# Splitting the expert weights of a transformer block during attention instead of after it, and a plain scatter in place of an adding one

## The edit

Each routed expert is now loaded while attention runs (the first one at the start of the kernel) and split there in seven pieces, two pieces in the first and second turn of four, three in the third, on ScalarE and GpSimd as before. After the third turn's pieces SyncE's queue stores the whole split expert (128 x 4272 float32, 2.19 MB) to DRAM, and when that is done loads the next raw one. After attention GpSimd's queue loads all eight split experts into w_all (2.19 MB each). Eleven shared tiles run ahead of the 39 routed ones and five behind them. A routed result is written by a plain indirect DMA to its own row of a buffer in DRAM, without waiting for the send before; at the end that buffer (two slots of 2048 x 256) is loaded, the two slots are added and the sum is added to x. The attention loop is written out in full, and the values are read in place instead of being copied for each turn. The tables of the attention lie in shared space.

```diff
-EARLY = NBLK
+EARLY = NBLK - 5
...
-ORDER = (0, 8, 7, 6, 5, 4, 3, 2, 1)
+ORDER = (0, 8, 7, 6, 5, 4, 1, 2, 3)
 FIRST_LATE = 6
+
+PIECES = ([(slice(0, P), slice(i * HIDP, (i + 1) * HIDP)) for i in range(2 * KT)]
+          + [(slice(0, HC), slice(UPC + i * E, UPC + (i + 1) * E)) for i in range(NHC)])
...
+    w_parts = nc.dram_tensor("w_parts", (NEXP, P, 2 * WC), f32r).ap()
+    y_rows = nc.dram_tensor("y_rows", (TOPK * TOK, E), f32).ap()
...
+        def shared_block(i):
+            return i if i < EARLY else i - NTILE if i >= EARLY + NTILE else None
...
+        def pieces_in(g):
+
+            k = g // UNROLL + 1
+            return {0: ([0], [1]), 1: ([2], [3]), 2: ([4], [5, 6]), 3: ([], [])}[g % UNROLL], k
...
+            sp.wait_ge(space_set, 1)
+            weights(ORDER[1])
...
+                k = g // UNROLL + 1
+                if u == 2:
+                    sp.wait_ge(w_lo_ready, split_count(k))
+                    sp.dma_start(w_parts[ORDER[k] - 1].bitcast(f32), w_split[:, :, :].bitcast(f32).rearrange("p h n -> p (h n)")).then_inc(w_saved, 16)
+                if u == 3 and k + 1 < EXPERTS:
+                    sp.wait_ge(w_saved, 16 * k)
+                    weights(ORDER[k + 1])
 
             for u in range(UNROLL):
                 turn(0, u, True, False)
-            with sp.Fori(1, GROUPS // UNROLL - 1) as n:
+            for n in range(1, GROUPS // UNROLL - 1):
...
+            for i in range(EARLY - 3):
                 shared_rows(i)
-            for i, e in enumerate(ORDER[FIRST_LATE:]):
-                weights(e)
-                shared_rows(ROWBUFS + i)
-            shared_rows(ROWBUFS + EXPERTS - FIRST_LATE)
             sp.wait_ge(routed, B)
             sp.dma_start(h2_rows[:, 2 * E:RW].rearrange("(n p) k -> p n k", p=P), gk[:, :, :]).then_inc(gates_kept, 16)
-            for i in range(ROWBUFS + EXPERTS - FIRST_LATE + 1, NBLK):
+            for i in range(EARLY - 3, EARLY):
                 shared_rows(i)
+            for i in range(EARLY + NTILE, TILES):
+                shared_rows(i)
+            for i in range(3):
+                sp.wait_ge(y_sent[(EARLY + NTILE - 1 - i) % 3], 16 * sends(EARLY + NTILE - 1 - i))
             for b in range(B):
-                sp.wait_ge(y_added, NB * b + NB)
+                for k in range(TOPK):
+                    sp.dma_start(y_in[:, k, b * NB:(b + 1) * NB, :], y_rows[k * TOK + b * T:k * TOK + (b + 1) * T, :]
+                                 .rearrange("(n p) e -> p n e", p=P)).then_inc(y_back[b], 16)
+            for b in range(B):
+                sp.wait_ge(out_ready, b + 1)
                 sp.dma_start(out[b * T:(b + 1) * T, :].rearrange("(n p) e -> p n e", p=P),
                              x_sb[:, b * NB:(b + 1) * NB, :]).then_inc(out_sent, 16)
             sp.wait_ge(out_sent, 16 * B)
-            sp.wait_ge(y_sent, 16 * NTILE)
...
+            def weight_rest(k, piece):
+                rows_of, cols = PIECES[piece]
+                pool.wait_ge(w_hi_ready, split_count(k, piece))
+                pool.tensor_tensor(weights_of(ORDER[k], 1)[rows_of, cols], raw_of(ORDER[k])[rows_of, cols],
+                                   weights_of(ORDER[k], 0)[rows_of, cols].bitcast(f32), ALU.subtract).then_inc(w_lo_ready, 1)
...
+                    for piece in {1: after6, 2: after9}.get(stage, ()):
+                        weight_rest(nth, piece)
...
-            root(1, var2, rstd2)
-            weight_rest(8, 0)
-            weight_rest(8, 1)
-            root(2, var2, rstd2)
-            weight_rest(7, 0)
-            weight_rest(7, 1)
-            root(3, var2, rstd2)
-            for e in (6, 5, 4):
-                weight_rest(e, 0)
-                weight_rest(e, 1)
+            def weights_again(e):
+                pool.dma_start(w_all[:, 2 * (e - 1) * WC:2 * e * WC], w_parts[e - 1]).then_inc(w_back[e], 16)
+
+            pool.wait_ge(normed, GROUPS)
+            pool.wait_ge(w_saved, 16 * NEXP)
+            for b in range(1, B):
+                for e in ORDER[2 * b - 1:min(2 * b + 1, FIRST_LATE)]:
+                    weights_again(e)
+                root(b, var2, rstd2)
+
+            pool.wait_ge(wo_mm, B)
+            pool.wait_ge(xn2_T, B)
+            for b in range(B):
+                pool.wait_ge(h2_kept[b], 16)
+            for e in ORDER[FIRST_LATE:-1]:
+                weights_again(e)
+            pool.wait_ge(lg_mm, B)
+            weights_again(ORDER[-1])
...
             def send(i):
-
                 j = i - EARLY
                 pool.wait_ge(y_scaled, i + 1)
-                if j:
-                    pool.wait_ge(y_sent, 16 * j)
-                pool.indirect_dma_start(out=out, out_offset=bass.IndirectOffsetOnAxis(to_row[:, j:j + 1], 0),
-                                        in_=y_sb[i % 3][:, :], in_offset=None, bounds_check=TOK - 1,
-                                        oob_is_err=False, compute_op=ALU.add).then_inc(y_sent, 16)
-
-            late = [(e, part) for e in ORDER[FIRST_LATE:] for part in range(2)]
+                pool.indirect_dma_start(out=y_rows, out_offset=bass.IndirectOffsetOnAxis(to_row[:, j:j + 1], 0),
+                                        in_=y_sb[i % 3][:, :], in_offset=None, bounds_check=TOPK * TOK - 1,
+                                        oob_is_err=False).then_inc(y_sent[i % 3], 16)
+
             for i in range(EARLY - ROWBUFS):
...
+                (after6, after9), nth = pieces_in(g)
+                for piece in after6:
+                    round_weights(nth, piece)
...
                 for k in range(7, 10):
                     exp(k, g, u % 2)
+                for piece in after9:
+                    round_weights(nth, piece)
...
-                if slot >= 2:
-                    for part in range(2):
-                        round_weights(ORDER[slot - 1], part)
...
-                    pe.wait_ge(w_lo_ready, 2 * EXPERTS)
+                    for e in ORDER[1:]:
+                        pe.wait_ge(w_back[e], 16)
...
+            def finish(b):
+
+                mine = slice(b * NB, (b + 1) * NB)
+                dve.wait_ge(y_back[b], 16 * TOPK)
+                own.link(dve.tensor_tensor(y_in[:, 0, mine, :], y_in[:, 0, mine, :], y_in[:, 1, mine, :], ALU.add))
+                dve.wait_ge(y_added, min(NB * b + NB, NBLK))
+                dve.tensor_tensor(x_sb[:, mine, :], x_sb[:, mine, :], y_in[:, 0, mine, :], ALU.add).then_inc(out_ready, 1)
```

More of the change, by code:

```diff
@@ L181, in build @@
         hT_lo = [sb(f"hT_lo{i}", [P, KT, P], f32r, turned) for i in range(2)]
+        sil = sb("sil", [P, HIDP], f32, turned)
+        hh = sb("hh", [P, HIDP], f32, turned)
         turned.close()
+        unsplit = ctx.enter_context(ExitStack())
+        w_raw = sb("w_raw", [P, 2, WC], f32, unsplit)
+        unsplit.close()
+        splitting = ctx.enter_context(ExitStack())
+        w_split = sb("w_split", [P, 2, WC], f32r, splitting)
+        splitting.close()
         turning = ctx.enter_context(ExitStack())
-        aT = [sb(f"aT{i}", [P, KT, T], f32, turning) for i in range(2)]
+        aT = [None, sb("aT1", [P, KT, T], f32, turning)]
         turning.close()
@@ L189, in build @@
         beginning.close()
-        sb("turned_space", [P, ROWBUFS * RW + 2 + 4 * KT * P], f32)
+        sb("turned_space", [P, ROWBUFS * RW + 2 + 4 * KT * P + 2 * HIDP + 8], f32)
         raw = ctx.enter_context(ExitStack())
-        w_raw = [sb(f"w_raw{e}", [P, 2, WC], f32, raw) for e in range(NEXP)]
+        y_in = sb("y_in", [P, TOPK, NBLK, E], f32, raw)
         raw.close()
+        behind = ctx.enter_context(ExitStack())
+        sb("w_all_space", [P, NEXP * 2 * WC], f32, behind)
+        aT[0] = sb("aT0", [P, KT, T], f32, behind)
+        behind.close()
         ffn = ctx.enter_context(ExitStack())
         w_all = sb("w_all", [P, NEXP * 2 * WC], f32r, ffn)
-        sil = sb("sil", [P, HIDP], f32, ffn)
-        hh = sb("hh", [P, HIDP], f32, ffn)
         hid_hi = sb("hid_hi", [P, NHC, P], f32r, ffn)
@@ L217, in build @@
         wo_ga = sb("wo_ga", [P, B, KT, E], f32, early)
+        during = early.enter_context(ExitStack())
+        max_T = [sb(f"max_T{i}", [NPART * GM, T], bf16, during) for i in range(2)]
+        mx = sb("mx", [P, NB, GM], f32, during)
+        mx_rest = sb("mx_rest", [P, NB, GM], f32, during)
+        mx_part = sb("mx_part", [P, NB, NPART, GM], bf16, during)
+        rsum = sb("rsum", [P, NB, 2, 2], f32, during)
+        o_w = sb("o_w", [P, NB, 2, 2, VD], f32, during)
+        o_d = sb("o_d", [P, NB, 2, VD], f32, during)
+        o_sq = sb("o_sq", [P, NB, 2, VD], f32, during)
+        o_ss = sb("o_ss", [P, NB, 2], f32, during)
+        during.close()
         late = early.enter_context(ExitStack())
@@ L278, in build @@
         w_in = [sem(f"w_in{i}") for i in range(EXPERTS)]
+        space_set = sem("space_set")
+        w_saved, w_back = sem("w_saved"), [sem(f"w_back{i}") for i in range(EXPERTS)]
         w_hi_ready, w_lo_ready = sem("w_hi_ready"), sem("w_lo_ready")
@@ L284, in build @@
```

(88 more changed lines are left out.)

107 lines of the change are left out of this document (37 added, 70 removed).

## The program it belongs to

```python
h = layernorm(x) * (1 + ca) + sa
x = x + ga * attention(h)      # differential attention, 16 heads, 2 maps each, head size 8, 8 value heads of 16, causal
h = layernorm(x) * (1 + cb) + sb
# feed-forward: one shared expert and 8 routed ones, two for each token; hidden size 341
shared = silu(h @ sw1.T) * (h @ sw3.T) @ sw2.T
probs = softmax(h @ wr.T); top_p, top_i = top_k(probs, 2); top_p /= sum(top_p)
u, v = einsum('bsd,ehd->bseh', h, ew1), einsum('bsd,ehd->bseh', h, ew3)
eo = einsum('bseh,edh->bsed', silu(u) * v, ew2)
x = x + gb * (shared + sum of the gates * eo)
```

## Where the time went without the edit

| what | value |
|---|---|
| time, median of 3 runs | 750.09 us (748.81 to 751.13) |
| the profiled execution | 746.21 us, span 744.4 us |
| busy over the span | PE 603.9, DVE 505.4, ACT 341.8, POOL 348.0 us |
| attention, 115 to 208 us | PE busy 92.34 of 93.00, DVE 82.97, ACT 69.55, POOL 48.74; granted clock 1.00 |
| 395 to 440 us | PE 33.31, DVE 33.68, ACT 9.30, POOL 17.24 of 45.00; granted clock 0.81 |
| 440 to 480 us | PE 13.44, DVE 32.26, ACT 12.62, POOL 21.00 of 40.00; granted clock 0.56 |
| routed tiles, 580 to 660 us | PE 64.99, DVE 35.95, ACT 22.88, POOL 43.72 of 80.00; granted clock 1.00 |
| one turn of attention, start to start | 9.27 us |
| one shared tile between 528 and 556 us, start to start | 3.5 us |
| GpSimd on one routed tile | send 1.57 us, fetch 0.98 us |
| wait of the first send for the stored shared output | 3.9 us |

### Profiler output for the unedited kernel

One profiled execution on the slowest core, in us unless ns is written; L12 is line 12 of the kernel. 1 busy time (PEld: TensorE's weight loads), 2 busy tenths in 40 slices (PEclk: granted clock), 3 DMA queues, 4 the chain that ended last, 5 costly groups with the idle time before them and its releaser, 6 DMA issues.

```text
span 744.4 us, 14522 instructions
## 1 busy us (share of the span) xinstructions
PE 603.9 (81%) x4510; PEld 412.0 (55%) x4510; DVE 505.4 (68%) x1097; ACT 341.8 (46%) x608; POOL 348.0 (47%) x471
## 2 busy tenths in 40 slices
PE   2794749999999999999996853485998888787882
PEld 2451325444444444444444742475997777777782
DVE  5551837999999999999977697788554444444441
ACT  0442127777777777777773313242333222222220
POOL 5201113555555555555564344465145555555552
PEclk9997659999999999999999865597999999999997
DMA  9043460111111111111100772710234444344430
GB/s 298 1 142 135 130 189 33 52 50 50 49 49 49 49 49 49 49 49 49 49 4 1 190 178 63 188 33 15 71 100 93 85 84 81 79 81 85 86 68 5
DMA packets 55915, 58.77 MB, mean 79 GB/s; under 512 B 15350, under 2 KB 47996, under 8 KB 55872
## 3 DMA queue, kind: packets, MB, share of 16 engines
q1 hardware_dynamic: 45728, 41.35, 18.8%
q0 software_dynamic: 8736, 14.47, 9.9%
q10 hardware_dynamic: 1408, 2.39, 0.8%
HBM read 42.55 MB, written 16.15 MB: 79 GB/s over the span
## 4 chain that ended last, share of the span: by engine, by line
PE 46%; DMA 22%; DVE 19%; issue 6%; SPq 3%; ACT 1%; POOL 1%; POOLq 1%; DVEq 0%; ACTq 0%
PE ps L896 27%; DMA out<-y_sb,to_row 16%; PE ps L947 10%; DVE mx L1315 5%; PE ps L953 2%; DMA rows<-h_rows,from_row 2%; DMA k_parts<-qk_part 1%; PE ps L920 1%; DVE xn L1234 1%; DVE bst L1210 1%; SPq L354 1%; DMA gb_bc<-mod_rows 1%; DMA q_x<-max_T 1%; DVE xn L1226 1%; DVE xn L1230 1%
## 5 line engine op out<-in xcount | busy, mean ns | idle before, releaser
L693 ACT ACTIVATE probs<-ps 128x512 f32<-128x512 f32 x320 | 185.9, 595 | 87.1 <-PE ps L896 77.0
L1315 DVE TENSOR_REDUCE mx<-ps 128x4 f32<-128x512 f32 (+2 forms) x192 | 191.9, 1042 | 37.6 <-PE ps L896 35.6
L896 PE MATMUL ps<-q_x,k_x 75*128 75x384 bf16 (+3 forms) x512 | 119.5, 308 | 10.7 <-DMA q_x<-max_T 9.6
L896 PE MATMUL ps<-k_x,q_x 72*128 72x384 bf16 (+3 forms) x512 | 106.5, 311 | 3.4 <-DVE mx L1315 1.1
L600 POOL DMA_INDIRECT out<-y_sb,to_row x39 | 61.4, 1574 | 75.2 <-DMA out<-y_sb,to_row 64.4
L947 PE MATMUL ps<-probs,v_grp 128*32 128x512 f32 (+3 forms) x1024 | 89.3, 445 | 0.0
L539 POOL TENSOR_TENSOR o_ss<-o_ss,minus_half 128x8 f32<-128x8 f32 x32 | 52.5, 1641 | 76.2 <-DVE o_ss L1353 76.2
L1508 DVE TENSOR_TENSOR hT_lo<-ps,hT_hi 128x256 fp32r<-128x256 f32 x55 | 23.3, 424 | 93.8 <-ACT hT_hi L772 93.7
L533 POOL TENSOR_SCALAR_AFFINE_SELECT probs<-probs 128x512 f32<-128x512 f32 x128 | 78.8, 625 | 0.0
L779 ACT ACTIVATE sil<-ps 128x342 f32<-128x342 f32 x55 | 25.1, 457 | 99.0 <-PE ps L896 89.1
L896 PEld LDWEIGHTS ps<-q_x,k_x 75*128 75x128 bf16 x512 | 39.2, 98 | 55.7 <-ACT probs L693 32.5
(11 more groups left out here) (180 smaller groups left out, 1056.2 us busy)
## 6 DMA issues: line engine op xcount, KB each, us to landing
q_x<-q_parts SPq DMA_DIRECT2D x32, 288.0 KB
k_x<-k_parts SPq DMA_DIRECT2D x32, 144.0 KB
w_raw<-wff_in SPq DMA_DIRECT2D x14, 256.0 KB
q_parts<-qk_part SPq DMA_DIRECT2D x24, 128.0 KB
w_raw<-wff_in SPq DMA_DIRECT2D x8, 336.0 KB
x_sb<-x_in SPq DMA_DIRECT2D x4, 512.0 KB, 6.8
h_rows<-gb_bc SPq DMA_DIRECT2D x4, 512.0 KB, 5.7
h_rows<-xn SPq DMA_DIRECT2D x4, 512.0 KB, 5.0
```

Source lines behind the costliest of these rows:

```text
L693: act.activation(probs[par][:, k, :], bank(ring(f"S{k}")), ACT.Exp).then_inc(exp_done, 1)
L896: return pe.matmul(o, lhsT, rhs, start=start, stop=stop, skip_group_check=True)
L1315: return dve.tensor_reduce(mx[:, n, c], src, AX.X, ALU.max).then_inc(max_done, 1)
```

## Forecast, written ahead of the run

It took TensorE to bound attention, VectorE the path behind it, and serial sends with late rows the routed tiles. Sum: 750 - 35 - 22 + 35 + 5 = 733, called 730 us as the stall may be partly hidden; range 700 to 755.

## Measured

Run time went up by 6.9%.

The changed kernel takes 801.06 us (798.27 to 806.97) against 749.91 us: the ratio is 1.069, 95% interval 1.063 to 1.076. It is slower by some 51 us where 730 us was forecast, and lies outside the range of 700 to 755 us. The profiled execution has a span of 805.2 us against 744.4 us, 60.8 us more. A run over 1.5% above the fastest of its kernel counts as slow, and the ratios are of fast runs alone.

| stage | before | after | difference |
|---|---|---|---|
| start to the last transpose of heads (end of attention) | 403.4 us | 502.4 us | +99.0 |
| from there to the first shared tile's hidden product | 75.9 us | 71.8 us | -4.2 |
| tiles, first to last hidden product | 248.1 us | 215.0 us | -33.1 |
| from there to the end | 17.0 us | 16.1 us | -0.9 |

A forecast was written before the change was run, and what follows sets the result against it.

The forecast's parts named there:

- routed tiles: Routed tiles: the plain scatter drops TensorE's wait for rows, 31 us off, plus 4 us off at the junction.
- VectorE's operations that no longer stretch: Behind attention: without GpSimd's weight subtractions VectorE's operations stop stretching, about 17 us plus some 5 us, 22 us off.
- stalls behind the stores: Attention: each of seven stores delays the next queries and maxima on the same queue, 5 us each, 35 us on.
- the pieces and the first load: 56 extra pieces on ScalarE and GpSimd in attention, perhaps 4 us, and the extra expert load at the start, 1 us.
- the way to a slower kernel: Attention: stores delay queries, keys and maxima by 9 us each and pieces hold up VectorE every turn: about 765 us; slower 0.16.
- The subtractions on GpSimd: Attention: GpSimd's share of the 56 extra pieces, which also stretch VectorE; with ScalarE's pieces perhaps 4 us on.
- the junction: At the junction of the tiles: the wait on the stored output goes, 4 us off.
- the first shared tiles: First shared tiles: VectorE's stretches beside GpSimd's subtractions go, some 5 us off.
- the 17 us: Behind attention, up to 476 us: the sum of VectorE's stretches beside GpSimd's subtractions, about 17 us off.
- an even end: End: loading 4 MB of results hides mostly behind five shared tiles; last sum and store replace three serial sends; no net change.
- The extra load at the start: Start of the kernel: the extra expert load costs 1 us.

## Review

### Why the prediction was wrong

The forecast was 730 us: 35 us off for routed tiles, 22 us off for VectorE's operations that no longer stretch, 35 us on for stalls behind the stores, 5 us on for the pieces and the first load. The kernel took 801.1 us against 749.9 us. The main cause is attention, which grew by 99 us in the profiled execution while everything behind it shrank by only 38 us. Two things that the change put there did it, GpSimd's subtractions (33.5 us) and the traffic of weights (47.5 us for seven of the eight experts), and both were shown by taking them away. The prediction had named both as the way to a slower kernel, at 765 us, with a chance of 0.16 for slower; both came, and cost more than that:

**The subtractions on GpSimd were priced at 4 us with ScalarE's pieces and cost 33.5 us: this step failed worst.** Without them the kernel took 767.5 us instead of 801.1 us. This is their price in the kernel as it was changed: with the store moved to GpSimd's queue, leaving them out gave only 3.1 us (774.7 to 771.5 us), as the shorter turns then ran into the raw loads. The mechanism had been seen in the profile before, behind attention, where a 128x256 comparison took 3.18 us beside GpSimd's subtractions and 0.42 us without them. The prediction counted it as a gain there and took it for small where the subtractions went. But VectorE had little slack in attention (82.97 us busy of 93 before), and the product of 16 columns that frees a PSUM bank for TensorE stands just where the pieces fall: 1.55 us instead of 0.29 us, and TensorE, busy 92.3 of 93 us before, stands 1.11 us behind it. Without the subtractions a turn that waits for no store went back from 10.5 to 9.25 us. What had to be asked is which VectorE operation comes at the moment of the piece and who waits for it, not what share of its time GpSimd is busy. The Trainium skill, page "SBUF — State Buffer", section "SBUF: two separate sides", says that a VectorE operation with two SBUF inputs and a GpSimd operation that reads SBUF shut each other out for a whole instruction instead of sharing. The trace agrees: the product ends within 0.1 us of GpSimd's piece (227.86 and 227.82 us), the second of two GpSimd operations that follow each other without a gap while it lasts.

**The traffic of weights in attention was priced at 35 us for seven stalls and cost 47.5 us for six of them.** With seven of the eight stores and their raw loads left out as well, the kernel took 720.0 us instead of 767.5 us. The last store stalls no turn, and the first, which was left in, still costs some 10 us (in the trace the five turns around it take 56.7 us instead of 46.3 us), so the term that was 35 us is about 58 us by this estimate. The wait behind a store was sized well: about 5 us forecast, 5.0 us on the mean of seven in the trace, from a store forecast at some 7 us that landed in 7.8 us. What the term left out is the clock. After such a wait the eight products that follow take 1.94 us instead of 1.07 us, at a granted clock of 0.50 (1.2 GHz), and in the kernel without the subtractions waits of 5.3 to 5.7 us cost 7.3 to 7.5 us, and one of 6.6 us 11.1 us. With the store cut to half the waits fell to 2.0 us on the mean, but four turns with one of 1.7 to 2.9 us still took 5.4 to 6.3 us more than without. The term also left out that SyncE itself waits for the store and then issues five raw loads: with the store on another queue and no subtractions the kernel took 771.5 us, and only when the raw loads were put behind the turn's own transfers (and the pieces into two turns of four) did it take 735.0 us.

**Order in the queue is not the whole of it.** With all bytes moved but in a kind order, the kernel took 735.0 us against 720.0 us with one store only. That the 16 DMA engines are shared by all queues is the explanation that fits, though no run isolates it: with the store alone moved to GpSimd's queue, TensorE got the maxima 7.0 us after their issue with no weights ahead of them on their queue. The Trainium skill, page "DMA: Bandwidth & Descriptors", section "Queues, rings and completion order", says that each DMA engine takes turns between the queues that have work for it, a packet at a time. By that rule a second queue shortens the wait but does not remove it, as seen there (1.4 to 1.9 us instead of 3.4 to 6.2 us). How the 15 us divide between slow landing and the clock after it stays open, as does the wide scatter of that kernel, 730 to 754 us in ten executions.

**Behind attention the forecast was 57 us off, and 38 us came.** The plain scatter did its work, but a routed tile fell to 3.94 us and not to 3.5 us: the gathered rows still come late in some tiles, 9.9 us of waits in all. The mean before had been 4.56 us and not the 4.3 us that the sum used, so this makes 24 us instead of 31 us. The tiles together became 33.1 us shorter; the other 9 us are what was forecast for the junction and the first shared tiles (4 and 5 us), and were not taken apart. VectorE's stretches went as forecast (0.43 us instead of 3.18 us for the comparison, and 17.8 us less of busy time up to the first tile), but most of the 17 us were given back: the norm waits 5.5 us for a store of its result, and the first shared tile waits 10.3 us for its rows. The stage became 4.2 us shorter only. The eight loads of split weights, 17.5 MB, run in the same stretch, and loads of rows land in 16.0 us there instead of 2.2 us; that they are the reason was not shown by a run. The forecast of an even end held: 16.1 against 17.0 us. The written-out loop and ScalarE's 56 pieces cost nothing that can be seen: with them in place four turns took 37.0 us against 37.1 us before. The extra load at the start, priced at 1 us, stands in the stretch that lost 3.5 us by the third turn.

So the sum of measured terms is: 749.9 us, with 29.9 us less for everything but seven experts' traffic and the subtractions (720.0 us), plus 47.5 us of traffic, plus 33.5 us of subtractions, 801.0 us. It closes because each kernel has one thing more than the one before; taken in another order the two prices could differ. The 29.9 us are already net of what was left in: attention ended 13.5 us later than before in that kernel, 3.4 us of it by the third turn and 10.4 us around its one store.

### What to carry to other kernels

Work moved into a stage whose main engine is busy 99% of the time must be priced against that engine's own chain: a GpSimd operation of 0.9 us, on a GpSimd that was busy 48.7 of 93 us, cost 1.1 us of TensorE's time, since it held up one small VectorE operation between them. Before a big transfer is put on a queue, look for the small one that a turn waits for on that queue, and count the queue's own waits too; then count the bytes, which delay it from other queues as well. For a TensorE-bound loop, price a wait at its length plus what the lower clock after it costs, here 1.8 to 4.5 us behind waits of 5.3 to 6.6 us. And where two losses share a loop, remove both before adding up what each gave: here 26 and 33.5 us apart were 29.5 us together.

### What the runs showed of the hardware

- In a loop that otherwise kept the granted clock at 1.00, each of the seven waits of TensorE of 3.4 to 6.2 us was followed by products at the lower clock (1.94 us instead of 1.07 us for the same eight). After shorter waits it came in some turns and not in others: after 1.39 us the eight products took 1.68 us, and after 1.58 us in the same execution 1.06 us.
- The same 2.19 MB store landed in 7.8 us from SyncE's queue and in 9.1 us from GpSimd's where nothing else was changed, and in 8.1 and 11.4 us without the subtractions; the loads of the same size from DRAM on GpSimd's queue, several at a time, took 15.2 us each.
- A plain indirect scatter of 128 rows landed in 2.4 us and held GpSimd for 1.0 us, against 3.8 us and 1.57 us for the adding one.
